# Writing down the kind of each of 200 work units of a pairwise-interaction kernel

**Profile.** One profiled execution on the slowest core, in us unless ns is written; L12 is line 12 of the kernel. 1 busy time (PEld: TensorE's weight loads), 2 busy tenths in 40 slices (PEclk: granted clock), 3 DMA queues, 4 the chain that ended last, 5 costly groups with the idle time before them and its releaser, 6 DMA issues.

```text
span 373.7 us, 7011 instructions
## 1 busy us (share of the span) xinstructions
PE 309.3 (83%) x2192; PEld 155.4 (42%) x2192; DVE 260.6 (70%) x278; ACT 230.9 (62%) x1783; POOL 217.8 (58%) x217
## 2 busy tenths in 40 slices
PE   0330225899999988889899999998999999999997
PEld 0110111335444343344445454555444444446664
DVE  0010103798999996899987778786779999996550
ACT  1000000898598967689965389989479998893003
POOL 5777750458878786887866686786567432230000
PEclk9999985999999999999999999999999999999999
DMA  3121211495534440441111643342833433000000
GB/s 75 25 56 25 68 21 42 122 316 196 186 130 131 128 137 22 148 160 26 24 28 47 177 141 98 102 134 69 308 127 127 139 126 110 32 1 3 0 2 0
DMA packets 12935, 35.57 MB, mean 95 GB/s; under 512 B 4705, under 2 KB 5985, under 8 KB 11618
## 3 DMA queue, kind: packets, MB, share of 16 engines
q1 hardware_dynamic: 7778, 29.88, 24.0%
q0 software_dynamic: 5120, 5.25, 6.7%
HBM read 35.12 MB, written 0.00 MB: 94 GB/s over the span
## 4 chain that ended last, share of the span: by engine, by line
PE 59%; another core or an unknown queue 13%; DVE 11%; issue 8%; ACT 6%; POOL 2%; DMA 1%; DVEq 0%
PE upsum L596 20%; PE upsum L591 12%; PE zbank L546 10%; DVE prod L665 9%; ACT prod L703 4%; PE upsum L490 4%; PE abank L490 3%; PE abank L468 2%; POOL emb L431 2%; PE upsum L558 2%; PE upsum L562 1%; DVE z L639 1%; PE abank L526 1%; PE upsum L615 1%
## 5 line engine op out<-in xcount | busy, mean ns | idle before, releaser
L703 ACT ACTIVATE prod<-prod 128x64 f32<-128x64 f32 x864 | 206.4, 243 | 5.2 <-issue 2.7
L431 POOL DMA_INDIRECT emb<-tbl,rows_id x160 | 152.1, 951 | 76.4 <-issue 37.7
L703 ACT ACTIVATION_READ_ACCUMULATOR prod<-prod 128x1 f32 x864 | 164.2, 190 | 0.5 <-issue 0.5
L665 DVE TENSOR_TENSOR prod<-upsum,emb 128x1024 f32<-128x1024 f32 x108 | 127.7, 1217 | 25.3 <-PE upsum L596 20.6
L596 PE MATMUL upsum<-w,xT 64*128 64x512 f32 x432 | 115.6, 632 | 15.9 <-ACT xT L680 11.4
L665 DVE TENSOR_TENSOR prod<-upsum,xT 128x1024 f32<-128x1024 f32 x72 | 85.7, 1217 | 34.5 <-remote 17.9
L448 POOL TENSOR_TENSOR prod<-prod 128x512 f32<-128x512 f32 x51 | 65.0, 1276 | 42.0 <-DVE prod L665 40.1
L591 PE MATMUL upsum<-xT,w 64*128 64x256 f32 x576 | 79.6, 400 | 7.9 <-issue 4.4
L591 PEld LDWEIGHTS upsum<-xT,w 64*128 64x128 f32 x576 | 53.7, 190 | 37.2 <-issue 19.4
L596 PEld LDWEIGHTS upsum<-w,xT 64*128 64x128 f32 x432 | 37.1, 187 | 61.4 <-DVE prod L665 25.3
L546 PE MATMUL zbank<-prod,sel 128*32 128x256 f32 x696 | 53.0, 391 | 0.6 <-issue 0.3
(11 more groups left out here) (42 smaller groups left out, 165.2 us busy)
## 6 DMA issues: line engine op xcount, KB each, us to landing
w<-W_top SPq DMA_DIRECT2D x2, 1792.0 KB
emb<-tbl,rows_id POOLq DMA_INDIRECT x160
w<-param SPq DMA_DIRECT2D x2, 1248.0 KB
w<-param SPq DMA_DIRECT2D x2, 1152.0 KB
w<-param SPq DMA_DIRECT2D x2, 1120.0 KB
w<-param SPq DMA_DIRECT2D x2, 1024.0 KB
w<-param SPq DMA_DIRECT2D x2, 992.0 KB
w<-param SPq DMA_DIRECT2D x2, 896.0 KB
```

Of the source, the lines that this page charges most:

```text
L431: pool.indirect_dma_start(emb[:, c, f, :], None, tables[f], bass.IndirectOffsetOnAxis(ap=rows_id[:, c, f:f + 1].bitcast(U32), axis=0),).th ...
L665: dve.tensor_tensor(to.rearrange("p (h q) -> p h q", h=2), t[:], f.broadcast_to([P, 2, BANK]), ALU.mult).then_inc(multiplied, 1)
L703: last = act.activation(ring[:, x * E:(x + 1) * E], ring[:, x * E:(x + 1) * E], ACT.Copy, accum_out=z_view(u)[:, x:x + 1])
```

**Old kernel.**

| | us |
|---|---|
| median of 3 runs | 375.33 (374.97 to 375.35) |
| the profiled execution | 375.51 |
| its span in the trace | 373.7 |
| TensorE (PE) busy | 309.3 (83%) |
| VectorE (DVE) busy | 260.6 (70%) |
| ScalarE (ACT) busy | 230.9 (62%) |
| GpSimd (POOL) busy | 217.8 (58%) |

**Task.**

```python
e = stack([tbl_f[ids[:, f]] for f in range(40)], axis=1)          # 512 x 40 x 64
z = einsum('bie,fie,bif->bi', e[:, rowidx], param, e[:, colidx])  # 512 x 780, param 64 x 780 x 64
h = concatenate([z, dense_ctx], axis=1)                           # 512 x 796
h = maximum(h @ W_top1 + b_top1, 0)
h = maximum(h @ W_top2 + b_top2, 0)
y = h @ W_top3
```

**Change tried.**

```diff
--- before.py
+++ after.py
@@ -37,12 +37,11 @@
 
 APART, LAYER_STEP = 3, 4
 
-NO_SCALAR = 14
-
 LAST_UNITS = 13
 
 
-SHARES = [(0, 0.55, 0.35, 0.1, 0.0), (14, 0.42, 0.33, 0.0, 0.25)]
+KINDS = ["CTCTVSCTTSSTCTTTSVSVCSVVSTTVSTCSSTTTTTVHTTCSSHSTTTTHSSHTCTTSSTTTSSTTTTVSCHSTTTTSSTTHSTTHSTCSSTTHHTTT",
+         "CTCTVHCSVVHTCHSTSSHVCSVVHSHSHTCSSHVTHSVSTTCVSSHTTSHTTHSTCHSTTSSTHSHSTTTTCSHTTSSTTTTHHSSHVTCHVTTTTTTT"]
 
 
 def cut_units(N, E, BB):
@@ -53,43 +52,34 @@
 
 
 
-    owed = {by: 0.0 for by in "TSVH"}
     units, stretches = [], []
-    total = 2 * sum((n - n % 2 + 2) // 4 * 2 - (n - n % 2) // 2 % 2 + n % 2 for n in range(N // 2))
 
     def add(**d):
-        at = [x for x in SHARES if x[0] <= len(units)][-1][1:]
-        for by, share in zip("TSVH", at):
-            owed[by] += share
-        if d["by"] != "C":
-            owed[d["by"]] -= 1
-        else:
-            owed["T"] -= 1
-        units.append(dict(d, q=len(stretches) - 1))
+        kinds = KINDS[d["s"]]
+        x = sum(1 for y in units if y["s"] == d["s"])
+        units.append(dict(d, by=kinds[x], q=len(stretches) - 1))
 
     for s in range(2):
         for n in range(N // 2):
             stretches.append({"s": s, "n": n, "first": len(units), "w": 0 if n % 2 == 0 else 3 * E})
             if n % 2:
-                add(s=s, n=n, by="C")
+                add(s=s, n=n)
+                assert units[-1]["by"] == "C"
             many = n - n % 2
             for m in range(0, many, 4):
                 if many - m < 4:
-                    add(s=s, n=n, by="T", m=m)
-                    continue
-                at = [x for x in SHARES if x[0] <= len(units)][-1][1:]
-                last = n == N // 2 - 1 and (s == 1 or m + 8 > many - 4)
-                if last or owed["T"] + at[0] >= 1:
-                    add(s=s, n=n, by="T", m=m)
-                    add(s=s, n=n, by="T", m=m + 2)
+                    assert KINDS[s][len(units) - s * len(KINDS[0])] == "T"
+                    add(s=s, n=n, m=m)
+                elif KINDS[s][len(units) - s * len(KINDS[0])] == "T":
+                    add(s=s, n=n, m=m)
+                    add(s=s, n=n, m=m + 2)
+                    assert units[-1]["by"] == "T"
                 else:
                     for c in range(2):
-                        at = [x for x in SHARES if x[0] <= len(units)][-1][1:]
-                        may = [by for by, share in zip("SVH", at[1:]) if share > 0 and (by != "S" or len(units) < total - NO_SCALAR and units[-1]["by"] != "S")]
-                        by = max(may, key=lambda by: owed[by])
-                        add(s=s, n=n, by=by, m=m, c=2 * s + c)
+                        add(s=s, n=n, m=m, c=2 * s + c)
+                        assert units[-1]["by"] in "SVH"
             stretches[-1]["end"] = len(units)
-    assert len(units) == total
+    assert len(units) == len(KINDS[0]) + len(KINDS[1])
 
 
     for s in range(2):
```

**Predicted.** Between 60 and 360 us it took VectorE as the limit in the first half, TensorE in the second. 4.1 us and 1.3 us less, reduced by about 1 us of waits, gave 375.3 - 4.4 = 370.9 us, range 365.5 to 376.5.

**After the run.** Run time went up by 1.8%.

The changed kernel takes 381.03 us (median of 10 runs, 379.72 to 384.0), the kernel before 374.73 us on the same chips: the ratio is 1.0183, with a 95% interval of 1.0152 to 1.0215. It is slower by 6.3 us. The profiled execution took 382.2 us, its span 380.2 us.

What follows compares the result with a forecast made beforehand.

Steps and rivals of the forecast that it cites:

- Second half, 1.3 us less: Second half of the batch: TensorE is the limit and loses 1.3 us; VectorE gains 8.6 us, where it had room.
- First half, 4.1 us less because VectorE reduces less: First half of the batch: VectorE is the limit and loses 4.1 us of reductions; TensorE gains 6.5 us.
- About 1 us for places where rows of T make TensorE wait: Taken off the expected gain: about 1 us for places where the row of T makes TensorE wait.
- GpSimd's relief of 22 halvings: On GpSimd: it loses 22 halvings, which are not on the path, so no time was counted for them.
- The strongest way to the other side: TensorE nearly full throughout: eight more turned units cost 5.2 us, VectorE's relief nothing; about 380 us; chance of slower 0.24.

**Why the prediction was wrong.**

The prediction said 370.9 us and faster; it came out at 381.03 us against 374.73 us. The main cause: while GpSimd issues gathers back to back, TensorE's signals that a tile is filled reach VectorE late, and the new kinds of the first half lose far more time by this than the old ones. The first half ended 13.0 us later; with the 120 late gathers replaced by plain loads it ends 3.5 us later, and the whole takes 361.44 us with the new kinds against 363.58 us with the old ones, so that 6.3 us slower turns into 2.1 us faster. That the old kinds lose less because VectorE had a lead of filled tiles is read from the traces.

- **Second half, 1.3 us less: right in direction, too small.** TensorE is the limit there, VectorE had room for the reductions, and the new second half alone, behind the old first half, took 370.22 us against 374.98 us: 4.8 us less. No run shows where the other 3.5 us came from.
- **First half, 4.1 us less because VectorE reduces less: this is the step that failed.** The new first half alone, with the old second half, took 383.9 us, 8.9 us more. The work did fall, though by less: between units 5 and 99 VectorE was busy 120.5 instead of 123.1 us. (Part of the gap is the price: a reduction recorded with 0.68 us starts at 107.49 us in the kernel before, and the next instruction at 108.08 us, so it cost 0.59 us.) But its idle time there rose from 12.4 to 28.7 us. I took an engine that is busy 19 of 20 us for one whose relief is paid out in time. What it is relieved of came back as waiting for TensorE.
- **About 1 us for places where rows of T make TensorE wait: the term that was mis-sized.** Even without the late gathers VectorE waits 5.3 us more between units 5 and 99, and the first half's last product stands 3.5 us later with the new kinds (196.1 against 192.5 us), where the forecast had it 3.1 us earlier. All of that, and more, is lost between units 10 and 30: 31.8 instead of 26.2 us. There VectorE has five reductions of kind V instead of one of V and four of H, 2.1 us more at 1.209 and 0.676 us each, and is idle 3.2 us more, waiting for TensorE, whose T stand close together. From unit 30 to 99 the new kinds are then 1.9 us faster.
- **The gathers: not in the prediction at all.** With them the same stretch from unit 30 to 99 is 9.4 us slower. Of the 16.3 us that VectorE idles more between units 5 and 99, 5.3 us stay without the late gathers (3.5 against 8.8 us) and 11.0 us go. GpSimd's relief of 22 halvings was rightly called off the path; its gathers, which the sum left out, were on it. In one place four gathers run from 108.00 to 112.71 us; three units of TensorE end at 110.98, 111.85 and 112.71 us, their signals arrive from 113.82 to 114.01 us, and VectorE has waited 2.78 us. In the kernel before, a like run of four gathers cost 0.81 us, as VectorE still had two filled tiles and a reduction to go on with.
- **The clock, an after-effect.** Three times a stretch of 3.4 us at the 1.2 GHz level began 1.6 to 2.3 us behind such a wait of VectorE, in which TensorE got no free tile; the kernel before has none after 66 us. At most half of each stretch is lost, 1.7 us, and that only where TensorE is the limit; the profile does not divide these 5 us, an estimate from above, from the wait itself. Nor do times go with clocks: of the changed kernel's executions one took 379.76 us at a mean clock of 0.973 and one 383.81 us at 0.996.
- **The strongest way to the other side, 380 us by eight more turned units at 0.65 us each: the right number by the wrong mechanism.** With the turned units of the first half put back from 46 to 36, as H, and the rows kept, the kernel took 385.77 us (381.79 to 386.5 us), not less, though this also gave VectorE 6.8 us of reductions. Nor is the order in rows the cause by itself: the same counts spread evenly took 393.19 us.

The Trainium skill (Perfetto Trace Analysis, Optimization Strategy) says that where the most contended engine changes over time, interleaving the regimes may help. Here it did not: interleaved, the same kinds took 393.19 us against 381.03 us in rows. VectorE's waits in the first half rose from 30.0 to 37.8 us; as both kernels have the late gathers, no run shows what interleaving does without them.

What stays open: that a lead of filled tiles is what covers the late signals is read from the traces, not isolated by a run. In the kernel before, none of the ten runs of four or more gathers in the first half ends in a single wait of VectorE of 2 us; in the changed kernel four of eleven end in one of 2.8 to 3.8 us, and a fifth such wait, of 3.5 us, ends behind a run of two that follows a run of four by 0.95 us. The kernel with evenly spread kinds and the one with ten units put back from T to H fit this by their long waits, but their sizes (12 and 5 us over the changed kernel) were not worked out. And replacing the gathers took away both GpSimd's issuing and the look-ups themselves; which of the two delays the signals was not tried. The changed kernel was not run beside the two without late gathers; each was compared with the kernel before measured beside it (374.73 and 372.13 us).

**What to carry to other kernels.**

A busy engine that is fed through a few buffers may be living on a lead: before taking work from it, look at what the lead covers, by looking for single long waits just where the lead runs out. Balance worked out from busy time over a whole stage says nothing on that: here a change of kinds was worth 4.8 us in one half and cost 8.9 us in the other. When a wait ends well after its producer's last instruction, look at which other engine was doing the same thing at the end of every such wait.

**What the runs showed of the hardware.**

Signals of TensorE were late while GpSimd issued gathers back to back. In these traces a gather takes 0.95 us and the next follows 0.30 us later; most signals whose matmuls ended in the first 2 us of four such gathers came at once; most later ones were held and came together about 2.0 us after the last gather began (1.6 us for most runs of two), the longest of the changed kernel, in a run of six gathers, 4.8 us behind its matmul. VectorE's were not held: of 171 recorded signals of its multiplications in the changed kernel none was more than 0.01 us behind. ScalarE was touched too: six of its signals came 0.45 to 2.51 us behind, and from 66 to 216 us it paused 7.5 us in all before its sums with nothing in the profile to wait for (3.2 us in the kernel before); without the late gathers no signal of ScalarE was over 0.01 us behind, and it had no such pause. With plain loads from SyncE in place of the 120 gathers, no signal after 66 us was over 0.46 us late, and the old kinds alone gained 8.5 us. The ends of matmuls in the trace are modelled, so it stays open whether the signal or the matmul itself is held; ScalarE's pauses suggest that there the engine was slowed, and not the signal alone. The Trainium skill (PSUM — Partial Sum Buffer, Engine vs sequencer instructions) says that an update attached to an engine instruction fires when the instruction completes. The trace of the changed kernel shows updates up to 4.8 us behind the recorded end of their matmul, an end that is modelled.
